# Spreading the scan's step sizes and input products: selection matmuls from a bf16 three-part split, or repeated fp32 DMA reads

**Trace summary.** How to read it: one execution, slowest core, us unless ns; L and a number is a source line. 1 busy time by engine, 2 the same in 40 slices (tenths; PEclk the granted TensorE clock), 3 DMA queues, 4 the chain that set the end, 5 groups by cost and what they waited for, 6 DMA issues and landing times.

```text
span 1042.1 us, 13951 instructions
## 1 busy us (share of the span) xinstructions
PE 824.0 (79%) x5114; PEld 386.9 (37%) x5152; DVE 640.7 (61%) x1461; ACT 616.1 (59%) x955; POOL 365.3 (35%) x376
## 2 busy tenths in 40 slices
...
DMA packets 19740, 30.07 MB, mean 29 GB/s; under 512 B 6104, under 2 KB 15832, under 8 KB 19544
## 3 DMA queue, kind: packets, MB, share of 16 engines
...
## 4 chain that ended last, share of the span: by engine, by line
PE 51%; ACT 21%; DVE 15%; issue 6%; POOL 3%; DMA 2%; SPq 1%; another core or an unknown queue 0%; POOLq 0%; DVEq 0%; ACTq 0%
ACT L501 6%; PE pB L1242 5%; PE pB L1251 5%; DVE hst L948 4%; PE pD L1337 4%; ACT dA L642 4%; ACT P L561 3%; ACT hid L568 3%; PE pC L1302 2%; PE pD L1345 2%; PE pA L1143 2%; DVE nmax L782 2%; POOL ln_rs L444 2%; PE pA L1151 2%; PE pA L1123 2%
## 5 line engine op out<-in xcount | busy, mean ns | idle before, releaser
L479 POOL TENSOR_TENSOR hc<-hst,Cr 128x512 f32<-128x512 f32 x128 | 163.6, 1282 | 132.8 <-DVE hst L948 132.6
L501 ACT ACT_TABLE_LOAD x114 | 146.3, 1283 | 2.7 <-PEq L1444 0.7
L444 POOL TENSOR_TENSOR ln_rs<-ln_ve,neg_half 128x4 f32<-128x4 f32 x56 | 60.2, 1076 | 249.0 <-DVE ln_ve L714 228.1
L568 ACT ACTIVATE hid<-pB,wts 128x512 f32<-128x512 f32 x128 | 80.9, 684 | 52.1 <-PE pB L1242 51.8
L471 POOL TENSOR_TENSOR acc<-acc,ye 128x256 f32<-128x256 f32 x56 | 42.4, 757 | 168.4 <-DVE ye L885 167.7
L782 DVE TENSOR_REDUCE nmax<-pA 128x1 f32<-128x512 f32 x128 | 84.3, 682 | 25.5 <-PE pA L1123 25.2
L642 ACT ACTIVATE dA<-pC,a_neg 128x512 f32<-128x512 f32 x120 | 82.7, 690 | 23.5 <-PE pC L1281 17.2
L561 ACT ACTIVATE P<-pA 128x512 f32<-128x512 f32 x118 | 70.7, 599 | 38.6 <-PE pA L1143 27.3
L1251 PE MATMUL pB<-hid,wts 128*64 128x256 f32 x512 | 74.1, 413 | 12.6 <-ACT hid L568 11.5
L1242 PE MATMUL pB<-x,wts 64*128 64x256 f32 x512 | 78.0, 426 | 6.0 <-DVE ye L885 4.2
L948 DVE TENSOR_TENSOR_SCAN hst<-dA,pC 128x512 f32<-128x512 f32 x64 | 77.5, 1211 | 3.5 <-ACT dA L642 3.4
...
## 6 DMA issues: line engine op xcount, KB each, us to landing
d_scr<-hc SPq DMA_DIRECT2D x8, 768.0 KB, 3.7
T<-d_scr SPq DMA_DIRECT2D x8, 768.0 KB, 5.3
...
```

The lines of the kernel that those rows point to most:

```text
L444: g.tensor_tensor(ln_rs[:, n, :], ln_ve[:, n, :], neg_half[:, :], ALU.pow).then_inc(sem[side + "_rstd"], 1)
L479: g.tensor_tensor(hc[:, k, :], hst[:, k % 2, :], Cr[:, :], ALU.mult).then_inc(sem["hc_ready"], 1)
L501: nc.scalar.preload_act_table_set(name)
L568: act(hid_of(b, e)[:, ch, :].rearrange("p (x c) -> p x c", x=2), expert_pairs(b)[e % len(expert_pairs(b))][:, :, HALF * ch:HALF * ch + HAL ...
```

**Starting point.**

- timed runs: 1044.33, 1042.43, 1046.13 us
- profiled execution: its own time / its span: 1044.03 / 1042.1 us
- granted TensorE clock, mean: 0.904 of full speed
- PE busy: 824.0 us (79%), 5,114 matmuls
- DVE busy: 640.7 us (61%)
- ACT busy: 616.1 us (59%), 114 table loads 146.3 us of it
- POOL busy: 365.3 us (35%)
- DMA: 30.07 MB, mean 29 GB/s; the hardware queue fills 8.9% of 16 engines
- chain that ended last: PE 51%, ACT 21%, DVE 15%, issue 6%, POOL 3%, DMA 2%

**Reference program.**

```python
dt = jax.nn.softplus(dt @ dt_proj_w.T + dt_proj_b)          # [B, L, 128]
A = -jnp.exp(A_log)                                          # [128, 16]
dA = jnp.exp(dt[..., None] * A)                              # [B, L, 128, 16]
dBu = dt[..., None] * Bs[:, :, None, :] * xi[..., None]      # dx = dt * xi, then times B
def step(h, inp):
    a, bu, c = inp
    h = a * h + bu
    y = jnp.einsum('bdn,bn->bd', h, c)
    return (h, y)
...
y = jnp.moveaxis(ys, 0, 1) + xi * D_ssm
y = y * jax.nn.silu(z)
return y @ out_proj_w.T + out_proj_b
```

```python
attn = jnp.einsum('bhnd,bhmd->bhnm', q, k) * SCALE
attn = jax.nn.softmax(attn, axis=-1)
out = jnp.einsum('bhnm,bhmd->bhnd', attn, v)
```

**Patch.** dt and dx are written to DRAM in fp32, without a split. Each group is then read straight to its 128 partitions by a DMA that reads 8 rows of 2 KB sixteen times (outermost dimension 16, lanes ordered state first): dt into the dA ring, where Exp works in place, dx into a new ring of four, from which VectorE multiplies into PSUM bank pair pC in every row. The selection matmuls, their weights and T go. The key copies of the attention, three DMAs of which two repeated their source, become six DMAs of 16 partitions. The constants that follow the order of lanes (w_xb, w_xc, a_log, sel_y) are laid out anew, some semaphores of the router are joined, and ORDER is new for every engine; SyncE's sequence grows from 40 to 304 letters.

```diff
+RA, RX = 4, 4
...
-    d_scr = nc.dram_tensor("d_scr", (2, 3, 128, S), bf16, kind="Internal").ap()
+    d_scr = nc.dram_tensor("d_scr", (2, 128, S), fp32, kind="Internal").ap()
...
-        T = sb("T", [128, 2, 4 * S], bf16)
-        dA = sb("dA", [128, 4, S])
+        dA = sb("dA", [128, RA, S])
+        dX = sb("dX", [128, RX, S])
@@ SyncE @@
-                for lo, p, times in ((0, 0, 3), (48, 1, 2), (80, 2, 1)):
-                    src = flat[1, p:p + 1].to_broadcast([times, DH, NH * S]) if times > 1 else flat[1, p]
-                    sp_.dma_start(KS[lo:lo + DH * times, :, :].rearrange("p h c -> p (h c)"), src).then_inc(sem["stack_in"], 16)
-
-            def dsplit(b):
-                sp_.wait_ge(sem["d_lo"], nth("d_lo", b))
-                sp_.dma_start(d_scr.rearrange("i p r c -> r (i p) c"), dp.rearrange("r i p c -> r (i p) c")).then_inc(sem["dparts_out"], 16)
-                yield
-                sp_.wait_ge(sem["dparts_out"], nth("dparts_out", b))
-                sp_.dma_start(T[0:96, :, :], d_scr.rearrange("i p (j r) c -> (p j) i (r c)", r=4)).then_inc(sem["dstack_in"], 16)
+                for lo, p in ((0, 0), (16, 0), (32, 0), (48, 1), (64, 1), (80, 2)):
+                    sp_.dma_start(KS[lo:lo + DH, :, :].rearrange("p h c -> p (h c)"), flat[1, p]).then_inc(sem["stack_in"], 16)
+
+            def spread(i, k):
+                return (d_scr[i].rearrange("(q a j) c -> a q j c", q=4, a=4)[k // 4, k % 4].unsqueeze(0).to_broadcast([NS, 8, S]))
+
+            def softplus(b):
+                for i, v in enumerate(("dt", "dx")):
+                    sp_.wait_ge(sem[v + "_ready"], nth(v + "_ready", b))
+                    sp_.dma_start(d_scr[i], dd[:, i, :]).then_inc(sem[v + "_out"], 16)
+                    yield
+
+            def decay(b, k):
+                if k == 0:
+                    sp_.wait_ge(sem["dt_out"], nth("dt_out", b))
+                if k >= RA:
+                    sp_.wait_ge(sem["scanned"], nth("scanned", b, k - RA + 1))
+                sp_.dma_start(dA[:, k % RA, :], spread(0, k)).then_inc(sem[f"dt_in{k % RA}"], 16)
+
+            def grp(b, k):
+                if k == 0:
+                    sp_.wait_ge(sem["dx_out"], nth("dx_out", b))
+                if k >= RX:
+                    sp_.wait_ge(sem["dbu_ready"], nth("dbu_ready", b, k - RX + 1))
+                sp_.dma_start(dX[:, k % RX, :], spread(1, k)).then_inc(sem[f"dx_in{k % RX}"], 16)
@@ ScalarE @@
-            def dsplit(b):
-                for i, ready in ((0, "dt_ready"), (1, "dx_ready")):
-                    yield
-                    a.wait_ge(sem[ready], nth(ready, b))
-                    act(dp[:, i, 0, :], dd[:, i, :], ACT.Copy).then_inc(sem["d_hi"], 1)
-                for i in range(2):
-                    yield
-                    a.wait_ge(sem["d_r"], nth("d_r", b, i + 1))
-                    act(dp[:, i, 1, :], dd_r[:, i, :], ACT.Copy).then_inc(sem["d_mid"], 1)
             def decay(b, k):
                 exps()
-                a.wait_ge(sem["dt_spread"], nth("dt_spread", b, k + 1))
-                if k >= 4:
-                    a.wait_ge(sem["scanned"], nth("scanned", b, k - 3))
-                act(dA[:, k % 4, :], dt_banks(b)[k % len(dt_banks(b))], ACT.Exp, scale=a_neg[:, k:k + 1]).then_inc(sem["da_ready"], 1)
+                a.wait_ge(sem[f"dt_in{k % RA}"], nth(f"dt_in{k % RA}", b, 16 * (k // RA) + 16))
+                act(dA[:, k % RA, :], dA[:, k % RA, :], ACT.Exp, scale=a_neg[:, k:k + 1]).then_inc(sem["da_ready"], 1)
@@ VectorE @@
-            def dsplit(b):
...
             def dbu(b, k):
-                bank = dx_banks(b)[k % len(dx_banks(b))]
-                v.wait_ge(sem["dx_spread"], nth("dx_spread", b, k + 1))
                 if k == 0:
                     v.wait_ge(sem["br_ready"], nth("br_ready", b))
-                tt(bank, bank, Br[:, :], ALU.mult).then_inc(sem["dbu_ready"], 1)
+                    v.wait_ge(sem["cr_ready"], nth("cr_ready", b))
+                if k >= 2:
+                    v.wait_ge(sem["scanned"], nth("scanned", b, k - 1))
+                v.wait_ge(sem[f"dx_in{k % RX}"], nth(f"dx_in{k % RX}", b, 16 * (k // RX) + 16))
+                tt(pC[:, k % 2, :], dX[:, k % RX, :], Br[:, :], ALU.mult).then_inc(sem["dbu_ready"], 1)
...
-                v.tensor_tensor_scan(hst[:, k % 2, :], dA[:, k % 4, :], dx_banks(b)[k % len(dx_banks(b))], 0.0, ALU.mult, ALU.add).then_inc(sem["scanned"], 1)
+                v.tensor_tensor_scan(hst[:, k % 2, :], dA[:, k % RA, :], pC[:, k % 2, :], 0.0, ALU.mult, ALU.add).then_inc(sem["scanned"], 1)
@@ TensorE @@
-                if b >= 5:
-                    pe.wait_ge(sem["scanned"], nth("scanned", b - 4))
...
-                mm(ring[k % len(ring)], sel_dn[:, k % 4, :], T[:, 0, S * (k // 4):S * (k // 4) + S], start=True, stop=True).then_inc(sem["dt_spread"], 1)
...
-                mm(ring[k % len(ring)], sel_dn[:, k % 4, :], T[:, 1, S * (k // 4):S * (k // 4) + S], start=True, stop=True).then_inc(sem["dx_spread"], 1)
...
             def ysum(b):
                 if y_bank(b) is C0:
-                    pe.wait_ge(sem["da_ready"], nth("da_ready", b))
+                    pe.wait_ge(sem["scanned"], nth("scanned", b, GROUPS - 1))
```

SyncE's order, its first letters of before and of after:

```diff
-        "AAAACCAAAACCDAACCAADCCAADCCAADCCDCCDCCDD"
+        "AAAACCCEEECCCCECACECAECECECECECECECECECEEAACCCEEECCCCECCECECECECECECECECECEEAADCCCEEECCCCECCECECEC"
...
```

More of the change, by code:

```diff
@@ L66 @@
     "qkv_done": 1, "qk_full": 1, "qk_hi": 1, "qk_r": 1, "qk_mid": 1, "qk_lo": 1, "v_ready": 1,
-    "parts_out": 32, "stack_in": 96, "s1_done": 16, "max_done": 16, "max_split": 4, "max_turned": 1, "max_in": 1,
+    "parts_out": 32, "stack_in": 144, "s1_done": 16, "max_done": 16, "max_split": 4, "max_turned": 1, "max_in": 1,
     "s2_done": 16, "exp_done": 16, "pv_done": NT, "o_ready": 1, "den_done": 1, "rec_ready": 1, "rec_spread": 1, "o_bf": 1,
     "wo_done": 1, "h1_ready": 1,
-    "lg0_done": 1, "lg0_in": 1, "top0": NT, "idx0": NT, "r0": 8, "e0": 1, "mask0": 1, "mp0": 4, "mt0_done": 1, "mt0_in": 1, "mbc0_done": 2, "mbc0_in": 2,
-    "lg1_done": 1, "lg1_in": 1, "top1": NT, "idx1": NT, "r1": 8, "e1": 1, "mask1": 1, "mp1": 4, "mt1_done": 1, "mt1_in": 1, "mbc1_done": 4, "mbc1_in": 4,
+    "lg0_done": 1, "lg0_in": 1, "r0": 2 * NT + 8, "e0": 1, "mask0": 1, "mp0": 4, "mt0_done": 1, "mt0_in": 1, "mbc0_done": 2, "mbc0_in": 2,
+    "lg1_done": 1, "lg1_in": 1, "r1": 2 * NT + 8, "e1": 1, "mask1": 1, "mp1": 4, "mt1_done": 1, "mt1_in": 1, "mbc1_done": 4, "mbc1_in": 4,
     "hid0_done": 9, "gelu0": 18, "w2_0_done": 9, "y0": 9, "acc0": 8,
@@ L77 @@
     "br_ready": 1, "cr_ready": 1, "dtp_done": 1, "sp_abs": 1, "sp_exp": 1, "sp_relu": 1, "sp_u1": 1, "sp_ln": 1, "sp_r": 1, "sp_t": 1,
-    "dt_ready": 1, "dx_ready": 1, "d_hi": 2, "d_r": 2, "d_mid": 2, "d_lo": 2, "dparts_out": 16, "dstack_in": 16,
-    "dt_spread": GROUPS, "dx_spread": GROUPS, "da_ready": GROUPS, "dbu_ready": GROUPS, "scanned": GROUPS,
+    "dt_ready": 1, "dx_ready": 1, "dt_out": 16, "dx_out": 16,
+    **{f"dt_in{i}": 16 * GROUPS // RA for i in range(RA)}, **{f"dx_in{i}": 16 * GROUPS // RX for i in range(RX)}, "da_ready": GROUPS, "dbu_ready": GROUPS, "scanned": GROUPS,
     "hc_ready": GROUPS, "y_sum": 1, "y2": 2, "out_done": 1, "s_ready": 1, "yln": 1,
@@ L91 @@
           + [f"{step}0_{e}" for e in range(1, 9) for step in ("up", "down")]),
-    "C": (["ln3a", "ln3b", "ln3c", "inproj", "conv", "xproj", "dtproj", "softplus", "dsplit"]
+    "C": (["ln3a", "ln3b", "ln3c", "inproj", "conv", "xproj", "dtproj", "softplus"]
           + [f"grp_{k}" for k in range(GROUPS)] + ["ysum", "yout"]),
@@ L117 @@
     "PE": (
[L118 to L127, removed]
@@ L128 @@
-        "EAACAEDCADBECABECDADBCDBDBCCCCDBDBCDBBDCBBDCBDCBDCBDCDBBDCDCCDBBDBBDBDBDBBDBBDBDBDDDCCEDEDECDEDCEDED"
-        "CEDECDCDEDCDECEECECDECDECDECDCDCCDCCDCDCDCDCDCDCDDDDCCCDDDDDDDDDDDCCEDEEDECEEDECDECDDECDDCDDECEDECDC"
-        "EDDECDDDCEEDCCCCCCCCCDDDDDDDDDDDDDDDDDDDDDDDDDDDDDDDDDDD"
+        "TTTTTTTTTTTTATTTAATAATAATAATAATAAAAAAATAAAAATAAAAAAATAAAAATAAAAAAABTBTBTBBBTBBBTBAATBAATBBAATBAABBAA"
+        "BTAABBAABBAATBBTABTABAAAAACATAACATACTACAACACCAAAAATATATATABTBBBBBBBAABAABAAAAABAABAABAABABBABABAAAAT"
@@ new lines @@
+        "AAAATABTACCBACTBCBAACBDBADATDATAADATBADTADCATDABDCTBDTCTBDCBDTBDBBAABAABAADBDAACAABCABCDABDAABDAATBD"
+        "TBDATBDADBAAAAAAAAAAAAATBDATBADTAAAAABDATDBABDABDTBDBDBDCCCDBCTDBCTDBTDBBCDBADACBDAATBDCAABDCBDAATAT"
+        "ADAABTADBADACABCCBADTBATADBADAADATADAADABTDBADADAADADADADAAAABDATBDABDABDBDBDBDCCDCBDCBDTCDBTDBBDCBA"
+        "ACDBAADTBDCAATCDBAADBADABDAABCADBADABACCDBADTBDTABDABTDADBDABDADADADAATDATDAAAAAAAAAADABDABTAADBDBTD"
+        "BCCDCBDTDBDBCDTBDCBADABCDABCAADBCDAACDAABTDBTDABDAABCDBAACCDBADATBDABDDBADBADTDBTDABDADTADADADAADAAA"
@@ L131 @@
+        "AAAAAAAAADBADBADBDABCCCDCBDCDBCDBCDBDBDBAADBAADCBACDBADAADAADBADCDBADAABCADBACDBADBDDABDABDADBDABDAD"
+        "ADADAADADAAAAAAAAAAADABDABDDBDBDBDBDBCCCDCBDCBDCBDCBBCDBCBDDDBCDCBDCBBDBDBBDBDDBBDBBDBBDBDDBDDDDDDDD"
```

(86 more changed lines are left out.)

25 lines of the change are left out of this document (4 added, 21 removed).

**Forecast.** The prediction took the in-order tensor engine to bound the kernel between start-up and last row. From 1044 us it subtracted 36 (6 us in six full rows) and 6 (last row), giving 1002 us, range 968 to 1036.

**Outcome.** Change in run time: -4.8%.

The changed kernel took 994.73 us (median of 4, 989.25 to 996.29) against 1043.96 us before (median of 4): a ratio of 0.952, 95% interval 0.948 to 0.956, or 49 us less.

A forecast was written before the change was run, and what follows sets the result against it.

The forecast's parts named there:

- The time and its place: Whole kernel: 1044 to 1002 us, 36 us from six full rows at 6 us each and about 6 from the last row.
- TensorE's 13 us: TensorE, each row: busy time removed with the 256 selection matmuls, 402 to 409 ns each, about 104 us in all.
- the stated range: Whole kernel: predicted time between 968 and 1036 us.
- the shortened way from dt to the first scan: Last row, where the split and its two transfers are exposed: their removal gains about 6 us.
- TensorE holds the pipeline, so about half of the matmuls' 104 us comes through: Between start-up and last row: in-order TensorE binds; about half of 13 us a row, 6 us, comes through over six rows.
- such a stretch: One of two 120 us stretches between start-up and last row; TensorE busy 103.73 and 103.48 us, one row takes about one.
- The reads take 3 us and stay hidden: DMA queue: 256 added reads of 256 KB, estimated 3 us each, hidden behind the groups.
- One slot's round: Ring of four slots: issue 0.4, read 3, Exp 0.7, scan 1.2, together 5.3 us; a group every 1.4 us.
- The queue's share: DMA queue: 67 MB of reads at 18 GB/s per engine fill some 22% of the engines.
- Six key copies: SyncE's queue: key copies named only as something reads might stand in front of; no gain from them in the sum.
- It ends slower if reads stretch to 11 us: Reads slowed by sixteen readers or SyncE's queue: 3.3 us a group, 104 us lost against 42 gained, 1106 us; slower 0.11.

**Why the forecast held, and which of its steps did not.**

The 49 us come from three parts together, of which none was shown to give them alone: the DMA reads in place of split and selection matmuls, the six key copies, and the new order of the engines. The largest part that a run shows by itself is the key copies: with three repeating copies put back alone, the changed kernel took 1027.8 us, so 33 of the 49 us hang on them. The other 16 belong to the reads and the new order together. Under the old order the reads and six copies gave nothing: they took 1108.1 us, 69 more than the 1039.1 of the kernel before, and up to 20 of these may come from where that run left the state sums.

**The time and its place: right, the size partly by luck.** Forecast were 1002 us, 6 us in each of six row periods and 6 in the last row. Measured: 994.7 us, 7.3 us in each of six periods (102.9 to 95.6 us) and 6.3 in the last row's scan stage. The six a row were half of TensorE's 13 us, and no measurement stood behind that half. The 33 us of the key copies were not in the sum; with three copies the same kernel took 1027.8 us, inside the stated range but 26 above the forecast. In the last row the shortened way from dt to the first scan, which the forecast named, gave 9.8 us, and 3.5 went back as the groups became slower.

**"TensorE holds the pipeline, so about half of the matmuls' 104 us comes through": this step failed.** With the selection matmuls cut from 512 to 64 columns in the kernel before (and A and B at zero), they fell from about 405 to about 220 ns, yet it took 1056.4 us, 1.5% more. The granted clock fell from 0.95 to 0.87 between 190 and 880 us, other matmuls grew (657 to 854 ns for the attention's product with V), and PE's busy time stayed at 821 us, 824 before. In the changed kernel, too, only 56 of 104 us went from PE's busy time, at a mean clock of 0.860 instead of 0.904. That the lighter TensorE has no share in the 49 us is not shown; the one run that took only this time away gained nothing. A high busy share was no proof that busy time taken away comes back. (The other engines, put at 84 to 89 us of such a stretch, were VectorE and ScalarE; GpSimd was busy for 47 to 49.) The page "TensorE: Matmul & The Clock Gate" of the Trainium skill, Part 1, says that the clock gate follows how busy the array has been; the trace agrees, with 0.95 against 0.87 where the selection matmuls had become shorter and A and B zero, and with 0.81 to 0.87 in the mean of every kernel without selection matmuls against 0.89 to 0.91 with them.

**"The reads take 3 us and stay hidden": half right.** They land in 3.9 us (dt) and 4.6 us (dx) in the median, at most 8.0. ScalarE waits 26.1 us for them and VectorE 10.8, and DMA holds 7% of the chain, 2% before. Under the old order ScalarE's wait was 71.2 us. One slot's round was put at 5.3 us, which over four slots is 1.3 us a group and not the 1.4 written; with the measured issue, landing, Exp and scan it is 0.5 + 3.9 + 0.7 + 1.2 = 6.3 us, or 1.6 a group, still under the 2.3 to 3.4 us that a group took. So it was right for throughput. What it missed is that an in-order engine that waits for a read holds up everything behind it, so the reads need an order made for them. The queue's share was right: some 22% of the engines forecast for the reads, 8.9 to 31.8% measured.

**"Six key copies": left out of the sum.** They appeared in the forecast only as something that SyncE might hold up. They are worth 33 us in the new order and 8 in the old one (1032.4 against 1040.3 us for the kernel before with them alone). With repeating copies the chain stood on them in seven rows for 6.4 to 9.2 us each; one of six lands in 2.4, and a row's keys stand complete 4.3 us sooner in the mean. "DMA: Bandwidth & Descriptors" of the Trainium skill, in the section on why a DMA increments its semaphore by 16, says that a DMA runs on the largest number of engines up to 16 that divides the slowest dimension of both patterns, and that each of them adds one to the semaphore: by that rule 3 or 2 for a repeat of 3 or 2, and 16 for 16 partitions. The trace agrees: the queue has 69 packets of 4 bytes for a row's three query and three key copies before (3 x 16 + 3 + 2 + 16), and 144 for its three query and six key copies after (9 x 16).

**"It ends slower if reads stretch to 11 us": did not occur.** The longest read took 8.0 us. The slow case that was real is another: the right reads under an order that expects 0.4 us matmuls, 1108.1 us.

What stays open: how much of the gain the new order would give without the reads; that kernel was not run. With orders found by one search for each, reads took 1096.0 us and matmuls 1113.9, so the mechanism is ahead by 18 us there; but both orders were poor, 80 to 100 us behind the kernels' own, and 18 us is not a share of the 49.
